# Two layers of attention in two streams: next batch's layer-0 projections moved to the other stream, heads scored one by one, the value band as matmuls

**Trace summary.** One profiled execution on the slowest core, in us unless ns is written; L12 is line 12 of the kernel. 1 busy time (PEld: TensorE's weight loads), 2 busy tenths in 40 slices (PEclk: granted clock), 3 DMA queues, 4 the chain that ended last, 5 costly groups with the idle time before them and its releaser, 6 DMA issues.

```text
span 2005.5 us, 34517 instructions
## 1 busy us (share of the span) xinstructions
PE 1524.4 (76%) x11228; PEld 1086.6 (54%) x11228; DVE 1226.3 (61%) x3320; ACT 940.3 (47%) x2729; POOL 671.7 (33%) x826
## 2 busy tenths in 40 slices
PE   4867895799679976898589858986798586899550
PEld 3544664466446654566456645665466455677340
DVE  4966766676657764776477746765676553233453
ACT  1643762376227721773167415751475153566220
POOL 2632333233323331333233232333233200444665
PEclk6988996899679976998599859995899698899775
DMA  6108400200020003000200011000100000121211
GB/s 153 42 1 275 174 1 11 53 1 1 11 53 1 2 10 54 1 1 4 59 3 1 1 42 23 1 1 28 31 1 1 11 15 2 51 59 50 69 48 54
DMA packets 58367, 70.50 MB, mean 35 GB/s; under 512 B 7632, under 2 KB 48592, under 8 KB 58064
## 3 DMA queue, kind: packets, MB, share of 16 engines
q1 hardware_dynamic: 49872, 57.80, 10.7%
q0 software_dynamic: 4096, 8.40, 1.5%
q10 hardware_dynamic: 4224, 2.10, 0.3%
HBM read 30.78 MB, written 37.49 MB: 34 GB/s over the span
## 4 chain that ended last, share of the span: by engine, by line
PE 56%; DVE 19%; issue 10%; ACT 6%; DMA 4%; POOL 4%; SPq 1%; DVEq 0%; ACTq 0%; POOLq 0%
PE psa L652 7%; PE psa L640 6%; PE psb L799 6%; PE psb L777 5%; PE psa L880 4%; DVE probT L1170 3%; PE psb L835 3%; DVE psa L1103 3%; PE psb L817 3%; PE psb L790 2%; PE psa L901 2%; PE psa L621 2%; PE psa L624 2%; DMA ks<-qk_parts 2%; POOL vp L597 2%
## 5 line engine op out<-in xcount | busy, mean ns | idle before, releaser
L523 POOL TENSOR_TENSOR pwin<-prob,second_sb 128x288 f32<-128x288 f32 (+1 forms) x256 | 200.1, 781 | 793.9 <-ACT prob L920 793.8
L920 ACT ACTIVATE prob<-psa,negmax 128x128 f32<-128x128 f32 (+1 forms) x480 | 249.0, 523 | 190.9 <-DVE negmax L1107 189.1
L652 PE MATMUL psa<-probT,vp 128*32 128x128 f32 x2560 | 199.7, 287 | 95.1 <-DVE probT L1170 57.1
L640 PE MATMUL psa<-first_sb,prob 128*128 128x128 f32 x1200 | 240.0, 301 | 21.3 <-ACT prob L920 11.3
L1103 DVE TENSOR_TENSOR psa<-psa,corr 128x256 f32<-128x256 f32 (+1 forms) x240 | 109.7, 457 | 201.3 <-PE psa L624 198.5
L652 PEld LDWEIGHTS psa<-probT,vp 128*32 128x32 f32 x2560 | 132.0, 113 | 151.8 <-issue 145.6
L1107 DVE TENSOR_REDUCE negmax<-psa 128x2 f32<-128x256 f32 (+1 forms) x240 | 197.8, 824 | 8.2
L513 POOL TENSOR_TENSOR corr<-cN,second_sb 128x288 f32<-128x288 f32 (+1 forms) x256 | 198.2, 775 | 12.6 <-DVE cN L1159 12.6
L640 PEld LDWEIGHTS psa<-first_sb,prob 128*128 128x128 f32 x1200 | 140.0, 148 | 105.4 <-issue 50.3
L799 PE MATMUL psb<-p1T,v 128*128 128x128 f32 x1280 | 190.0, 279 | 3.0 <-DVE p1T L1320 1.7
L777 PE MATMUL psb<-k,q 128*128 128x128 f32 (+3 forms) x512 | 183.6, 442 | 7.3 <-DVE q L1306 7.0
(11 more groups left out here) (235 smaller groups left out, 2816.3 us busy)
## 6 DMA issues: line engine op xcount, KB each, us to landing
sent<-x SPq DMA_DIRECT2D x37, 512.0 KB, 10.0
qk_parts<-probT SPq DMA_DIRECT2D x16, 384.0 KB, 2.6
qs<-qk_parts SPq DMA_DIRECT2D x96, 64.0 KB
ks<-qk_parts SPq DMA_DIRECT2D x96, 64.0 KB
ks<-sent SPq DMA_DIRECT2D x78, 64.0 KB, 1.9
sent<-ks SPq DMA_DIRECT2D x78, 64.0 KB, 1.6
we_sb<-in_we SPq DMA_DIRECT2D x1, 4352.0 KB, 23.9
x_sb<-in_x SPq DMA_DIRECT2D x8, 256.0 KB, 12.9
```

The costliest lines, as they stand in the source:

```text
L523: pool.tensor_tensor(pwin[:, p % 2, :, w0:WG, :], prob[:, p % 2, :, n - (WG - w0) * R:n].rearrange("p h (w r) -> p h w r", r=R), near[:, w ...
L640: ins = pe.transpose(turned_at(b, par)[:, P * j:P * j + P], prob[:, p % 2, par, P * j:P * j + P], ident[:])
L652: ins = pe.matmul(psa[s:s + STRIP, XB, 0:P], vp[:, j, h + par, :], probT[:, p % 2, par, j, :], start=(j == 0), stop=(j == t))
L920: act.activation(prob[:, p % 2, par, 0:n], scores_at(b, p)[:, par, 0:n], ACT.Exp, bias=negmax[:, p, par:par + 1], accum_out=rowsum[:, t, h ...
```

**Starting point.**

| | before |
|---|---|
| median of 3 runs | 2013.01 us (2008.72 to 2014.66) |
| profiled execution's own time | 2007.28 us |
| span of the profile | 2005.5 us |
| mean granted TensorE clock | 0.851 |
| PE busy | 1524.4 us, 76% |
| DVE busy | 1226.3 us, 61% |
| ACT busy | 940.3 us, 47% |
| POOL busy | 671.7 us, 33% |

**Reference program.**

```python
x = layernorm(x + L0_attn(x)); x = layernorm(x + L0_ffn(x))     # x: (8, 512, 128)
x = layernorm(x + L1_attn(x)); x = layernorm(x + L1_ffn(x))

def L0_attn(x):                         # 16 heads of 8, causal, clipped relative positions
    scores = einsum('bhid,bhjd->bhij', q, k) + einsum('bhid,ijd->bhij', q, rel_k[clip(j - i, -16, 16) + 16])
    attn = softmax(where(causal, -inf, scores) / sqrt(8))
    ctx = einsum('bhij,bhjd->bhid', attn, v) + einsum('bhij,ijd->bhid', attn, rel_v[clip(j - i, -16, 16) + 16])
    return ctx @ W_o + b_o
# L0_ffn: sigmoid-gated, mixes each row with the row before; L1_attn: 8 heads of 128, one k and v, causal
# L1_ffn: 8 experts of 352, two picked per row
```

**Patch.** The projections of batch b+1 (`PRE`) become the first steps of stream B beside batch b, in `psb`; `xb` and `cN` get two buffers, `parts` moves into `p1`, and the stacks are refilled in two halves as soon as the scores that read the old half are done. `END` becomes part of `MAIN`. Batch 0 gets the same order as the others, with stream A's banks alone. Scores, maximum and exponential go head by head, with one bank for each parity. The window of near positions is cut from the transposed probabilities, and two to four matmuls of 32 columns per pair (`bands`) add it to the bank of the values, which come one pair later. Row sums come as a column of ones in `vp`. At the end `close` applies the relative values and the sums for all heads; the context's transposes and VectorE's reduction go. New tables come with the inputs. All order strings are replaced.

```diff
-        MAIN = [("open", 0)]
+        MAIN = [("score", 0), ("score", 1)]
         for p in range(PAIRS):
-            MAIN += [(kind, p) for kind in ("turn0", "score", "turn1", "ctx", "value")]
+            MAIN += [("score", 2 * p + 2), ("turn", 2 * p), ("band", p), ("score", 2 * p + 3), ("turn", 2 * p + 1), ("value", p)]
+        MAIN += [("value", PAIRS)]
+        MAIN += [("band", PAIRS), ("band", PAIRS + 1)]
         LN = range(LN_PARTS)
         MAIN += [("post", i) for i in range(4)] + [("ln0", i) for i in LN]
-        MAIN += [("post", i) for i in range(4, 7)]
-        END = [("post", 7)] + [("ln1", i) for i in LN]
+        MAIN += [("post", i) for i in range(4, 8)] + [("ln1", i) for i in LN]
...
-            for b in range(1, NB):
-                interleave([(b, s) for s in MAIN] + [(b + 1, s) for s in PRE] + [(b, s) for s in END],
-                           [(b - 1, s) for s in steps_b], step_a, step_b, order)
+            for b in range(NB):
+                interleave([(b, s) for s in MAIN], [(b + 1, s) for s in PRE] + [(b - 1 if b else NB, s) for s in steps_b],
+                           step_a, step_b, order)
...
+            def stack(b, k):
+                if b:
+                    sp.wait_ge(score_mm, units(b - 1, HEADS, HEADS // 2 * (k + 1)))
                 sp.wait_ge(parts_out, units(b, 32, 32))
+                hp = slice(HP // 2 * k, HP // 2 * (k + 1))
...
             def window(b, p):
...
+                ins = pool.tensor_tensor(pwin[:, p % 2, :, 0:P], probT[:, p % 2, :, t, :],
+                                         nearT[:, 0:P].unsqueeze(1).broadcast_to([P, 2, P]), ALU.mult)
+                if t:
+                    ins = pool.tensor_tensor(pwin[:, p % 2, :, P:WIN], probT[:, p % 2, :, t - 1, 0:R],
+                                             nearT[:, P:WIN].unsqueeze(1).broadcast_to([P, 2, R]), ALU.mult)
...
+            def scores(b, u):
+                g, t, q, h, n, w0 = pair(u // 2)
+                s = 64 * (u % 2)
+                if u == 0:
+                    pe.wait_ge(stack_in[0], 16 * len(STACK) * (b + 1))
+                    if b:
+                        pe.wait_ge(ffn_a, 2 * b)
+                if u == HEADS // 2:
+                    pe.wait_ge(stack_in[1], 16 * len(STACK) * (b + 1))
+                if u >= 2:
+                    pe.wait_ge(exp_done, units(b, HEADS, u - 1))
+                pe.matmul(scores_at(u)[:, 0:n], qs[s:s + KS, h // 2, P * t:P * t + P], ks[s:s + KS, h // 2, 0:n],
+                          start=True, stop=False)
+                pe.matmul(scores_at(u)[:, n - P:n], ident_b[:], causal[:], start=False, stop=True).then_inc(score_mm, 1)
...
+            def bands(b, p):
+                g, t, q, h, n, w0 = pair(p)
+                pe.wait_ge(pwin_ready, units(b, PAIRS, p + 1))
+                for par in range(2):
+                    s = STRIP * (2 * q + par)
+                    ins = pe.matmul(psa[s:s + STRIP, XB, P * t:P * t + P], pick, pwin[:, p % 2, par, 0:P],
+                                    start=False, stop=(t == 0))
+                if t:
+                    for par in range(2):
+                        s = STRIP * (2 * q + par)
+                        ins = pe.matmul(psa[s:s + STRIP, XB, P * t:P * t + R], pick, pwin[:, p % 2, par, P:WIN],
+                                        start=False, stop=True)
+                ins.then_inc(band_mm, 1)
+
+            def close(b, groups):
+                for g in groups:
+                    ins = pe.matmul(psa[STRIP * g:STRIP * (g + 1), 1, :], spread_sum, ctx_all[:, g, :], start=True, stop=True)
+                ins.then_inc(sum_mm, 1)
+                for r in range(R):
+                    for g in groups:
+                        ins = pe.matmul(psa[STRIP * g:STRIP * (g + 1), 0, STRIP * r:STRIP * (r + 1)], rel_turn[:, r, :],
+                                        ctx_all[:, g, :].rearrange("p (a r) -> p r a", r=R)[:, r, :], start=True, stop=True)
+                ins.then_inc(crel_mm, 1)
...
             def step_b(b, kind, i):
+                if kind == "pre" and i == 0:
+                    pe.wait_ge(x_in, 16 * b + 16)
+                    if b >= 3:
+                        pe.wait_ge(slot_v, units(b - 3, SLOTS, SLOTS))
+                    transpose_tiles(psb[:, XB, :], x_sb, xT_mm)
...
                 if kind == "in" and i == 0:
                     pe.wait_ge(x2_ready, TT * (b + 1))
+                    if b + 2 < NB:
+                        pe.wait_ge(cN_ev, units(b + 2, 2, 2))
...
-            def unit_max(b, p):
+            def unit_max(b, u):
...
+                dve.tensor_reduce(negmax[:, u // 2, u % 2:u % 2 + 1], scores_at(u)[:, 0:n], AX.X, ALU.max,
+                                  negate=True).then_inc(max_ready, 1)
```

More of the change, by code:

```diff
@@ L38 @@
 PAIRS = G0 * TT * 2
+HEADS = 2 * PAIRS
 H1 = 8
@@ L384, in turned1_at, with closed_group @@
             return psb[:, TB]
[L386 to L403, removed]
+        def closed_group(i):
+            p = i - 1
+            return p // (2 * TT) - 1 if p % (2 * TT) == 0 and p else None
         def lead1(b):
@@ L468, in _ @@
                     sp.dma_start(sent[g][r:r + n].rearrange("(p k) c -> p (k c)", p=P), zeros[:, 0:n // P * C]).then_inc(zeroed, 16)
[L469 to L473, removed]
+            for b in range(1, NB):
+                if b + 1 < NB:
+                    fetch(b + 1)
+                send(b)
+                stack(b, 0)
+                stack(b, 1)
             def load(g, n):
@@ L505, in _ @@
             pool.wait_ge(setup_zero, 3)
+            pool.memset(vp[:, :, :, D0:D0 + 1], 1.0).then_inc(setup_zero, 1)
             def spread(b, p):
@@ L537, in step_a, with step_b @@
                     inverse_root(b, 2, int(kind == "ln1"), norm_a)
+                if kind == "tables" and i == 1:
+                    pool.wait_ge(second_in, 16)
+                    copy_v(0, 0)
+                    copy_v(0, 1)
+                if kind == "value" and i == PAIRS // 2 + 4 and b + 1 < NB:
+                    copy_v(b + 1, 0)
+                if kind == "band" and i == PAIRS + 1 and b + 1 < NB:
+                    copy_v(b + 1, 1)
+                if kind == "score" and i < 2:
+                    spread(b, i)
+                if kind == "turn" and i % 2:
+                    window(b, i // 2)
+                if kind == "score" and i >= 2 and i % 2 == 0 and i // 2 + 1 < PAIRS:
+                    spread(b, i // 2 + 1)
+            def step_b(b, kind, i):
                 if kind == "pre" and i == 0:
                     pool.wait_ge(x_in, 16 * b + 16)
-                    if not is_first(b):
-                        pool.wait_ge(res_ready, 2 * b - 1)
-                    pool.tensor_tensor(xb[:], x_sb[:], bo_sb[:].unsqueeze(1).broadcast_to([P, TT, C]),
+                    if b >= 2:
+                        pool.wait_ge(res_ready, 2 * (b - 2) + 1)
+                    pool.tensor_tensor(xb[:, b % 2], x_sb[:], bo_sb[:].unsqueeze(1).broadcast_to([P, TT, C]),
                                        ALU.add).then_inc(x_free, 1)
@@ L551, in step_a @@
                     pool.tensor_tensor(parts[:, 1, 2, :], qkT[:, 1, :], parts[:, 1, 1, :], ALU.subtract).then_inc(k_split, 1)
-                if kind == "tables" and i == 1:
-                    pool.wait_ge(second_in, 16)
-                if kind == "open":
-                    spread(b, 0)
-                    spread(b, 1)
-                if kind == "turn0":
-                    window(b, i)
-                if kind == "score" and i + 2 < PAIRS:
-                    spread(b, i + 2)
-            def step_b(b, kind, i):
                 if kind == "ln0" and i == 1:
@@ L639, in turn_prob @@
+            def turn_prob(b, u):
+                g, t, q, h, n, w0 = pair(u // 2)
+                pe.wait_ge(exp_done, units(b, HEADS, u + 1))
+                if u == 0 and b:
+                    pe.wait_ge(rv_ready, b)
+                elif u % 2:
+                    pe.wait_ge(pT_ev_a, units(b, PAIRS, u // 2 + 1))
+                elif u:
+                    pe.wait_ge(pT_ev_v, units(b, PAIRS, u // 2))
                 for j in range(t + 1):
-                    ins = pe.transpose(turned_at(b, par)[:, P * j:P * j + P], prob[:, p % 2, par, P * j:P * j + P], ident[:])
+                    ins = pe.transpose(psa[:, TB, P * j:P * j + P], prob[:, u // 2 % 2, u % 2, P * j:P * j + P], ident[:])
@@ L646, in values @@
                 pe.wait_ge(pT_ev_v, units(b, PAIRS, p + 1))
-                if q == 0 and p and not alone(b, 0):
-                    pe.wait_ge(ctxn_ready, units(b, U0, p // 2))
+                if p % (PAIRS // 2) == 0:
+                    pe.wait_ge(v_copied, units(b, 2, 2 * p // PAIRS + 1))
+                if p == 0 and b:
+                    pe.wait_ge(x1T_ev, b)
+                elif p and p % (2 * TT) == 0:
+                    pe.wait_ge(ctx_ev, units(b, G0, g))
                 for j in range(t + 1):
@@ L703, in step_a @@
```

(177 more changed lines are left out.)

415 lines of the change are left out of this document (144 added, 271 removed).

**Effect.** Change in run time: -6.0%.

The changed kernel takes 1889.28 us (median of 4 runs, 1888.61 to 1891.97), the kernel before 2010.97 us beside it: ratio 0.9396, 95% interval 0.9376 to 0.9415, or 121.7 us. The profiled span fell from 2005.5 to 1887.2 us. TensorE is busy for 1579.9 us instead of 1524.4, in a shorter span; the mean granted clock rose from 0.851 to 0.896.

The account below looks back on a forecast made before the run. TensorE was taken to bound the dense stretch, a latency chain the time between batches. Gap savings less paid-back work cut the pitch from 205 to about 193 us, 80 to 90 us over seven batches: 1930 us, range 1865 to 2000.

Parts of the forecast that it names:

- TensorE bounds the dense stretch: Dense stretch of each batch: TensorE is the bound, 45.88 of 50 us busy at full clock, VectorE 37.85.
- 20 to 25 us of the gap disappear: Between batches: early projections and stacks, and no closing normalization before next scores, remove 20 to 25 us; 25 to 30 remain.
- some 6 us: Closing normalization behind the projections, between batches: next scores no longer need it, some 6 us.
- 10 to 13 us paid back, less 3: Dense stretch, per batch: added TensorE work costs net 10 to 13 us; trimmed eviction waits return perhaps 3 us.
- 5.4 + 4 + 9 - 4.7: Dense stretch, per batch: query tables 5.4 us, other projections 4, band products some 9, minus context transposes 4.7.
- Values a pair later, "perhaps 3 us": Dense stretch: values products one pair later should trim waits for evictions, perhaps 3 us.
- Batch 0 about even, tail unchanged: Batch 0 loses its second set of banks but also the projections behind it, about even; the tail of experts stays.
- The way to a slower kernel: Turned heads' single bank and pool's window stall TensorE; dense stretch grows 30 us per batch, about 2055 us; slower: chance 0.11.

**Why the prediction was right, and where its terms were off.**

The direction was right, and the time lies in the range: some 81 us were forecast, half as much again, 121.7, was measured. The main cause is that the next batch's projections and the load of its stacks (the split queries and keys, read back from memory) left the chain between two batches: with the projections alone put back behind the feed-forward, the changed kernel takes 1970.0 instead of 1889.3 us, so 80.8 of the 121.7 us hang on their place; with only the stacks' loads delayed it takes 1951.4 us. The other 41 us come from the rest of the change, whose parts could not be told apart by undoing one.

The forecast was a sum: a shorter gap between two batches, less work paid back in the dense stretch, where layer 0 of one batch runs beside layer 1 of the batch before. Batches followed each other every 207.85 us and now do every 189.36: 18.5 us less, where 12 were forecast. Two terms were too small, the gap's and the price's, and their errors partly cancelled, so that the time came out as near as it did is in part luck.

- **TensorE bounds the dense stretch: held.** With the projections put back it is busy for 135.7 of 136.9 us of that stretch, and leaving out most of the band's columns shortened the run by 36.8 us.
- **20 to 25 us of the gap disappear: too small.** The gap from a batch's last scores to the next batch's first fell by 33.1 us, from 74.4 to 41.3. The projections' place gives 23.3 of them (64.6 us with them put back). That equals the forecast by chance: the forecast's named parts are 13.6 us for the projections and 6 for the closing normalization, while the 23.3 are 12 for the projections and 11 for the stacks' loads, as delaying those alone showed, and these loads had no price of their own. What was mis-sized is what lies behind the projections: "some 6 us" were forecast, and before, 22.1 us passed from the end of the last projection product (987.4) to the next scores (1009.6). Two things held them there. The stacks came late: by the trace's DMA records their last packet ended at 1003.0, and in the seven gaps 0.6 to 7.3 us before the next scores. TensorE's order came on top: it had the first transposes and projections of layer 1 (stream B), which need the normalization, in front of the scores. With the projections put back, scores start 11.2 us after the last projection product, as soon as the first half of the stacks has landed. So the other 10 us of the gap go with the refill in two halves and with the new order together; how much goes with each was not tried alone.
- **10 to 13 us paid back, less 3: too small as well.** The forecast's own parts, 5.4 + 4 + 9 - 4.7, add up to 13.7 and not to 10 to 13. The dense stretch grew by 15.1 us. The projections' work takes 12.0 of it (9.4 were forecast). For the band products 9 were forecast, with 112 products priced by records of the trace, of which each values product has two; by products the same price would have given 18 us. The run without most of the band's columns was 4.6 us per batch shorter; what the 64 short products that it kept cost is open. Not in the sum was that heads scored singly lose an overlap: one 512-column scores product took 0.39 us and so did two, in two halves of the array. The Trainium skill, "TensorEngine Tiling (Array Packing)", Key Properties, says that independent tiles can run matmuls in parallel, and this trace agrees with its 0.39 us for one or two.
- **Values a pair later, "perhaps 3 us": the wrong step.** TensorE stood idle for 13.7 us per batch in front of the values products, and all of it went. Nor is it a term that can be added: the lag alone made the kernel before slower, 2031.4 against 2009.9 us, while taking the lag of values and bands out of the changed kernel cost 293 us, and issuing both heads' scores together cost 181. These parts depend on each other and on the order strings. Whether the kernel before would have won with new strings alone was not tried.
- **Batch 0 about even, tail unchanged: two errors that partly cancel.** First scores came 14.1 us earlier. The stacks' loads were issued from 20.1 us on before and from 20.3 after, but the first scores now wait for their first half alone, 6.2 us instead of 14.6 us for the whole. Batch 0 was 7.4 us shorter, its dense stretch 27 us longer and its gap 34 us shorter. From batch 7's first scores on, the kernel became 14.1 us slower: 8.6 us are batch 7's longer dense stretch, which no shorter gap to a next batch pays for, and the other 5.5 us, behind its last scores, were not followed.
- **The way to a slower kernel was real, but not as it was told.** The fear was that one bank for turned heads (transposed probabilities) and the window of near positions that GpSimd cuts ahead of the band products stall TensorE, and that the dense stretch grows by 30 us. With values and bands a pair earlier the dense stretch was 31.7 us longer, 180.6 us, and the kernel took 2182.6. But TensorE waited there in front of the values products, for VectorE's copies of the turned heads (219.2 us in the whole run); the transposes waited 0.4 us for the bank, and GpSimd's window held TensorE up once, for 1.3 us.

**What to carry to other kernels.**

Look in front of a latency chain for work that needs nothing of it, and put it where another stream's engines are full: 23 us less in the gap for 12 us more in the dense stretch was worth 81 us in eight batches. When a stage is restructured together with its issue order, don't price its parts one by one: undoing three of them one at a time cost 81, 293 and 181 us, of a gain of 122. And read the idle column of a row before guessing what a lag can save there: it showed 13.7 us per batch where 3 were guessed. It is no bound, though: the lag alone removed that wait and moved it to the next products, and taking it out again cost 293 us with 219 us of idle time in the row.

**What the runs showed of the hardware that was not expected.**

- A scores product of 48 rows and 512 columns in bf16 took 0.39 us alone, and two of them, on the two halves of the array's rows, 0.39 us together:

```profile
255.09 0.39 PE L632 MATMUL psa<-ks,qs 48*128 48x512 bf16 x1
```

```profile
860.88 0.39 PE L621 MATMUL psa<-ks,qs 48*128 48x512 bf16 x2
```

The first is the kernel after, one product; the second the kernel before, two products; both from TensorE's timeline in a dense stretch.

- VectorE's reciprocal of 128x512 elements took 3.36 us, five times the 0.67 us of an addition of the same shape, and it lies in the new chain between the last values and the output projection. VectorE's timeline in a gap of the kernel after:

```profile
891.71 3.36 DVE L1146 RECIPROCAL bandT<-psa 128x512 f32<-128x512 f32 x1 [1.72 <-PE psa L682]
895.17 1.05 DVE L1149 TENSOR_TENSOR crel<-psa,bandT 128x512 f32<-128x512 f32 x1
...
897.85 0.67 DVE L1154 TENSOR_TENSOR res_a<-psa,xb 128x512 f32<-128x512 f32 x1
```

The Trainium skill, "VectorE: DVE Perf Modes", "Walkthrough: the 8-slice pipeline in each mode", says that the reciprocal is an iterated divide; the ratio here fits that, without showing it.
